# Last stage of a decoder kernel: scores and mask on four quarters of TensorE, one bank per head, with values, mask and scores at the head of TensorE's tick

### What is the reference?

```python
def local_attention(q, k, v):                 # per batch row b, head h; blocks of w = 32
    bq = q.reshape(b, h, nw, w, d)
    bk2, bv2 = (look(bk), look(bv))           # each block sees the one before it and itself
    mask = (it < jb) | (it > jb + w) | (jb == -1)
    sim = jnp.einsum('bhwie,bhwje->bhwij', bq, bk2) * QK_SCALE
    sim = jnp.where(mask, -jnp.finfo(sim.dtype).max, sim)
    attn = jax.nn.softmax(sim, -1)
    return jnp.einsum('bhwij,bhwje->bhwie', attn, bv2).reshape(b, h, n, d)

def attn_layer(x, Wqkv, qs, ksc, Wo):
    q, k, v = jnp.split(x @ Wqkv, 3, -1)      # 16 heads of 64
    q = l2norm(q) * qs; k = l2norm(k) * ksc   # then rotary tables with a scale on both
    ...
    return local_attention(q, k, v) @ Wo

def ffn_layer(x, g, bln, W1, b1, W2, b2):
    a, gate = jnp.split(layernorm(x) @ W1 + b1, 2, -1)
    return a * jax.nn.gelu(gate, approximate=False) @ W2 + b2

for i in range(6):                            # x is 4 x 256 x 128, float32
    x = attn_layer(shift_tokens(x), Wqkv[i], q_scale[i], k_scale[i], Wo[i]) + x
    x = ffn_layer(shift_tokens(x), ln_g[i], ln_b[i], W1[i], b1[i], W2[i], b2[i]) + x
```

### What does the change do?

TensorE's tick begins with the values of group s - 3, then mask and scores of group s, then the projections and the rest as before. The four blocks are laid on both halves of the partitions (blocks 0 and 1 on the lower, 2 and 3 on the upper), and each head has a bank of its own, 4 or 5, which all groups use; the scores so wait for the exponentials of the group before. Each score product keeps its 64 rows of the array by head and takes its 64 columns by block. The mask is four products of 64 rows instead of one of 128. ScalarE stores the heads' values under the index of the same tick; the layout of probabilities, maxima and mask follows.

```diff
--- before.py
+++ after.py
@@ -1980,7 +1980,7 @@
 
             def turned_from(w):
 
-                return (KEYS + DH) * w + (WINDOW, -WINDOW, 0, -WINDOW)[w]
+                return (KEYS + DH) * w - (WINDOW if w % 2 else 0)
 
             def until(eng, sig, count):
 
@@ -2000,11 +2000,8 @@
                 heads, v_bank = bank[:, 7, 0:N], bank[:, 7, :]
                 spare = bank[:, 2, :]
 
-                def score_bank(g):
-                    return bank[:, 4 + g % 2, 0:BLOCKS * KEYS]
-
                 def score_blocks(g):
-                    return score_bank(g).rearrange("p (w k) -> p w k", w=BLOCKS)
+                    return bank[:, 4:6, 0:2 * KEYS].rearrange("p h (r k) -> p h r k", r=2)
 
                 @block.sync
                 def _(sp):
@@ -2065,6 +2062,44 @@
                             pe.wait_ge(sig.sem, sig.at(0, count))
 
                     for s in TICKS:
+                        g = s - VALUES
+                        if 0 <= g < G:
+                            m, c = group(g)
+                            pe.wait_ge(moved.sem, moved.at(0, g + 1))
+                            if c % 4 == 0:
+
+                                j = g // 4
+                                pe.wait_ge(mid_in[j % 4].sem, mid_in[j % 4].at(j // 4, 2))
+
+                            until(pe, stored, g)
+                            until(pe, v_copied, values_in)
+                            given = flat_p[:, g % 3, :].rearrange("p (h r a q) -> p h r a q", h=2, r=2, a=2)
+                            for w0, w1_, r0, r1, a, own in ((0, 2, 0, 2, 0, vals[:, m % 3, 0, :]), (2, 3, 0, 1, 1, mid[:, m % 2, :]),
+                                                            (3, 4, 1, 2, 1, vals[:, m % 3, 1, :])):
+                                for h in range(2):
+                                    last = nc.tensor.matmul(heads[rows_of(h), w0 * QB:w1_ * QB], own[:, c * D + h * DH:c * D + (h + 1) * DH],
+                                                            given[:, h, r0:r1, a, :], start=True, stop=True)
+                            last.then_inc(summed.sem, 1)
+                        g = s
+                        if 0 <= g < G:
+                            until_copied(pe, g)
+
+                            until(pe, exped, g)
+                            for a in range(2):
+                                for h in range(2):
+                                    nc.tensor.matmul(bank[rows_of(a), 4 + h, 0:2 * KEYS], ident16[rows_of(h), rows_of(h)],
+                                                     window16[rows_of(h), a * 2 * KEYS:(a + 1) * 2 * KEYS], start=True, stop=False)
+                            for r in range(2):
+                                for a in range(2):
+                                    w = 2 * a + r
+                                    k0 = max(0, w * QB - WINDOW)
+                                    n = (w + 1) * QB - k0
+                                    for h in range(2):
+                                        last = nc.tensor.matmul(bank[rows_of(a), 4 + h, r * KEYS:r * KEYS + n],
+                                                                qk_T[rows_of(h), g % 2, 0, w * QB:(w + 1) * QB],
+                                                                qk_T[rows_of(h), g % 2, 1, k0:k0 + n],
+                                                                start=False, stop=(r == 1))
+                            last.then_inc(scored.sem, 1)
                         u = at_tick(s, PROJ, 2, S)
                         if u is not None:
                             m, c, t = step_of(u)
@@ -2089,26 +2124,11 @@
                             nc.tensor.matmul(qk_bank[1], own, w_qkv[:, INNER + c * BANK:INNER + (c + 1) * BANK],
                                              start=True, stop=True).then_inc(k_filled.sem, 1)
 
-                            until(pe, stored, min(G, s - VALUES))
+                            until(pe, stored, min(G, s - VALUES + 1))
                             until(pe, v_copied, u)
                             nc.tensor.matmul(v_bank, own, w_qkv[:, 2 * INNER + c * BANK:2 * INNER + (c + 1) * BANK],
                                              start=True, stop=True).then_inc(v_filled.sem, 1)
                             values_in = u + 1
-                        g = s
-                        if 0 <= g < G:
-                            until_copied(pe, g)
-
-                            until(pe, exped, g - 1)
-                            nc.tensor.matmul(score_bank(g), ident16[:, :], window16[:, :], start=True, stop=False)
-                            for w in range(BLOCKS):
-                                k0 = max(0, w * QB - WINDOW)
-                                first = w * KEYS + (WINDOW if w == 0 else 0)
-                                for h in range(2):
-                                    last = nc.tensor.matmul(bank[rows_of(h), 4 + g % 2, first:(w + 1) * KEYS],
-                                                            qk_T[rows_of(h), g % 2, 0, w * QB:(w + 1) * QB],
-                                                            qk_T[rows_of(h), g % 2, 1, k0:(w + 1) * QB],
-                                                            start=False, stop=(w == BLOCKS - 1))
-                            last.then_inc(scored.sem, 1)
                         g = s + TURN
                         if 0 <= g < G:
                             m, c = group(g)
@@ -2208,24 +2228,6 @@
                             last.then_inc(down_made.sem, 1)
                             held = [(down_added, n + 1)]
 
-                        g = s - VALUES
-                        if 0 <= g < G:
-                            m, c = group(g)
-                            pe.wait_ge(moved.sem, moved.at(0, g + 1))
-                            if c % 4 == 0:
-
-                                j = g // 4
-                                pe.wait_ge(mid_in[j % 4].sem, mid_in[j % 4].at(j // 4, 2))
-
-                            until(pe, stored, g)
-                            until(pe, v_copied, values_in)
-                            given = flat_p[:, g % 3, :].rearrange("p (w h q) -> p w h q", w=BLOCKS, h=2)
-                            for w0, w1_, own in ((0, 2, vals[:, m % 3, 0, :]), (2, 3, mid[:, m % 2, :]), (3, 4, vals[:, m % 3, 1, :])):
-                                for h in range(2):
-                                    last = nc.tensor.matmul(heads[rows_of(h), w0 * QB:w1_ * QB], own[:, c * D + h * DH:c * D + (h + 1) * DH],
-                                                            given[:, w0:w1_, h, :], start=True, stop=True)
-                            last.then_inc(summed.sem, 1)
-
                 @block.scalar
                 def _(act):
                     def square(u, s, filled):
@@ -2236,7 +2238,7 @@
                         nc.scalar.activation(squares[:, u % 2, s, :], qk_bank[s], ACT.Square).then_inc(squared.sem, 1)
 
                     for s in TICKS:
-                        g = s - VALUES - 1
+                        g = s - VALUES
                         if 0 <= g < G:
                             m, c = group(g)
                             act.wait_ge(summed.sem, summed.at(0, g + 1))
@@ -2269,7 +2271,7 @@
 
                             until(act, flipped, g - 2)
                             for w in range(BLOCKS):
-                                last = nc.scalar.activation(prob_blocks(g)[:, w, :], score_blocks(g)[:, w, :], ACT.Exp,
+                                last = nc.scalar.activation(prob_blocks(g)[:, w, :], score_blocks(g)[:, w // 2, w % 2, :], ACT.Exp,
                                                             bias=maxima[:, g % 4, w:w + 1], accum_out=sums[:, g % 4, w:w + 1])
                             last.then_inc(exped.sem, 1)
                         g = s + TURN
@@ -2405,7 +2407,8 @@
                         g = s
                         if 0 <= g < G:
                             dve.wait_ge(scored.sem, scored.at(0, g + 1))
-                            nc.vector.tensor_reduce(maxima[:, g % 4, :], score_blocks(g), AX.X, ALU.max, negate=True).then_inc(maxed.sem, 1)
+                            nc.vector.tensor_reduce(maxima[:, g % 4, :].rearrange("p (h r) -> p h r", h=2), score_blocks(g), AX.X, ALU.max,
+                                                    negate=True).then_inc(maxed.sem, 1)
                         n = at_tick(s, BOTH + 1, PER, JOBS)
                         if n is not None:
                             l, b = job(n)
@@ -2526,7 +2529,8 @@
     keep = np.stack([j <= i, j >= i], 1)
 
     key, row, blk = np.arange(KEYS)[None, None, :], (np.arange(P) % DH)[:, None, None], np.arange(4)[None, :, None]
-    keep_window = ((row <= key) & (key <= row + WINDOW) & ((blk > 0) | (key >= WINDOW))).reshape(P, 4 * KEYS)
+    behind = key - np.where(blk > 0, WINDOW, 0)
+    keep_window = ((row - WINDOW <= behind) & (behind <= row)).reshape(P, 4 * KEYS)
 
     def rotation(width):
```

### What does the profiler show before the change?

How to read it: one execution, slowest core, us unless ns; L and a number is a source line. 1 busy time by engine, 2 the same in 40 slices (tenths; PEclk the granted TensorE clock), 3 DMA queues, 4 the chain that set the end, 5 groups by cost and what they waited for, 6 DMA issues and landing times. The chain is left out here.

```text
span 2892.6 us, 56780 instructions
## 1 busy us (share of the span) xinstructions
PE 2589.2 (90%) x20009; PEld 1658.0 (57%) x20009; DVE 1775.8 (61%) x4074; ACT 1536.8 (53%) x4979; POOL 1363.5 (47%) x1981
## 2 busy tenths in 40 slices
PE   6999978898989979867499997899999999999997
PEld 3555545555646646545345554466666666666665
DVE  4566655545657745554645554777777777777773
ACT  1455535524747736532135553566666666666664
POOL 0444434302536614300014443877777777777772
PEclk8899988999989989988679998999999999999998
DMA  2000000010000000000000001010010101011000
GB/s 69 1 1 1 1 8 2 12 33 5 2 4 2 2 33 1 6 1 8 22 6 1 1 1 51 20 34 20 21 36 27 34 23 31 23 31 34 20 25 7
DMA packets 45706, 47.77 MB, mean 17 GB/s; under 512 B 11947, under 2 KB 31413, under 8 KB 45430
## 3 DMA queue, kind: packets, MB, share of 16 engines
q1 hardware_dynamic: 45430, 44.18, 5.5%
HBM read 31.05 MB, written 0.52 MB: 11 GB/s over the span
## 5 line engine op out<-in xcount | busy, mean ns | idle before, releaser
L1033 DVE TENSOR_REDUCE negmax<-scores 128x1 f32<-128x508 f32 (+4 forms) x512 | 212.5, 467 | 215.1 <-PE scores L918 183.9
L2272 ACT ACTIVATE net_probs<-bank,net_negmax 128x96 f32<-128x96 f32 x768 | 250.9, 339 | 172.8 <-DVE net_negmax L2408 172.6
L1013 POOL TENSOR_TENSOR l_xattn_probs<-l_xattn_probs,rowinv 128x512 f32<-128x512 f32 x128 | 130.3, 1039 | 421.3 <-DVE rowinv L1025 421.3
L1013 POOL TENSOR_TENSOR lora_probs<-lora_probs,rowinv 128x508 f32<-128x508 f32 (+1 forms) x256 | 149.5, 617 | 246.5 <-DVE rowinv L1025 246.5
L2334 POOL TENSOR_TENSOR net_probs<-net_probs,net_inverse 128x384 f32<-128x384 f32 x192 | 158.7, 827 | 216.8 <-DVE net_inverse L2404 216.8
L2408 DVE TENSOR_REDUCE net_negmax<-bank 128x4 f32<-128x384 f32 x192 | 106.3, 554 | 245.1 <-PE bank L2107 244.4
L2326 POOL TENSOR_TENSOR net_rope<-net_rope,net_sin_parts 128x512 f32<-128x512 f32 x192 | 244.0, 1271 | 7.6 <-DVE net_sin_parts L2378 7.6
L2347 POOL TENSOR_TENSOR net_rope<-net_rope,net_head_inv 128x512 f32<-128x512 f32 x192 | 201.2, 1048 | 7.5 <-POOL net_head_inv L1880 0.9
L124 DVE COPY turned<-flip 128x512 f32<-128x512 f32 (+3 forms) x280 | 163.0, 582 | 64.5 <-PE flip L945 52.6
L918 PE MATMUL scores<-kT,qM 64*128 64x512 f32 (+2 forms) x768 | 191.3, 575 | 5.9 <-ACT kT L122 2.4
L739 DVE TENSOR_REDUCE negmax<-scores 128x2 f32<-128x256 f32 (+2 forms) x192 | 157.6, 822 | 62.2 <-PE scores L647 35.5
(11 more groups left out here) (434 smaller groups left out, 6535.1 us busy)
## 6 DMA issues: line engine op xcount, KB each, us to landing
net_w_qkv<-in_L_ffn_Wqkv SPq DMA_DIRECT2D x12, 768.0 KB, 5.7
net_vals_between<-net_vals SPq DMA_DIRECT2D x48, 192.0 KB, 2.5
net_w_out<-in_L_ffn_Wo SPq DMA_DIRECT2D x6, 512.0 KB, 4.2
net_vals_between<-net_vals SPq DMA_DIRECT2D x48, 64.0 KB, 2.0
moe_w<-in_L_ffn_w13T SPq DMA_DIRECT2D x8, 256.0 KB, 2.8
net_w<-in_L_ffn_W SPq DMA_DIRECT2D x6, 341.0 KB
moe_w<-in_L_ffn_w2T SPq DMA_DIRECT2D x8, 128.0 KB, 2.3
ctx_tok<-in_ctx SPq DMA_DIRECT2D x1, 768.0 KB, 6.6
```

Source lines behind the costliest of these rows:

```text
L1013: last = nc.gpsimd.tensor_tensor(own, own, rowinv[:, u * tail + w:u * tail + w + 1].to_broadcast([P, k1 - k0]), ALU.mult)
L1033: last = nc.vector.tensor_reduce(negmax[:, u * tail + w:u * tail + w + 1], scores[:, 2 * qt + h, k0:k1], AX.X, ALU.max, negate=True)
L2272: last = nc.scalar.activation(prob_blocks(g)[:, w, :], score_blocks(g)[:, w, :], ACT.Exp, bias=maxima[:, g % 4, w:w + 1], accum_out=sums[: ...
```

### How fast was the old version?

| what | before |
|---|---|
| time, median of three | 2900.07 us |
| time of the profiled execution / its span | 2894.76 / 2892.6 us |
| busy over the span: PE, DVE, ACT, POOL | 90%, 61%, 53%, 47% |
| busy in 2250 to 2450 us (200 us of the last stage): PE, DVE, ACT, POOL | 191.81, 145.21, 132.73, 150.64 us |
| granted TensorE clock there | 1.00 of full speed |
| ACT square of q or k, 128x512, mean in 2000 to 2700 us | 599 ns |
| ACT copy of v, mean there | 597 ns |
| ACT copy of the turned q and k, mean there | 607 ns |
| chain: k projection of the tick after the output projection, in two jobs that follow each other | at 2323.40 and 2366.98 us (43.58 us apart) |
| chain: transposes of q, k / of probabilities; gates; values, each in one tick | 0.59 / 0.44; 0.86; 0.60 us |
| chain: output projection, once in a job | 3.57 us |

### Did it help?

Run time went up by 0.81%.

The changed kernel took 2920.84 us, the median of five runs (2917.94 to 2931.66), against 2900.07 us before. The ratio of the times is 1.0081, with a 95% interval from 1.0054 to 1.0107: slower by 0.8%. The execution profiled after is the one of 2931.66 us, with a span of 2929.5 us; it is the slowest of the five.

The account below looks back on a forecast made before the run. It took TensorE to set most of the order, with ScalarE, then VectorE and GpSimd, leading the rest of the chain. +1.4 us a job over 24 jobs gave +34, lowered to +25: 2925 us, range 2865 to 2960 (8 in 10).

Parts of the forecast that it names:

- Mask and scores go from 0.94 to about 0.5 us: On TensorE, four quarters at once cut mask and scores per tick, saving 0.4 us a tick if TensorE alone counted.
- An even tick cannot be shorter than 4.9 us, an odd one than 5.0: Least tick lengths: even through projection, square and four VectorE steps (4.9 us), odd through projections and ScalarE's copies and exponentials (5.0).
- a layer norm that ends 1.0 us sooner: Followed through one job, the layer norm was to end about 1.0 us sooner.
- a loss of 2.8 us in ticks 7 and 0: Followed through one job, ticks 7 and 0 were to lose about 2.8 us.
- an unchanged GELU stretch: The job's stretch with the GELU was to keep its length, no gain or loss.
- an unchanged tick of the output projection: This tick stays TensorE's, its gain cancelled by projections that used to run ahead of the wait: no net change.
- The total: Over 24 jobs, +1.4 us a job makes +34 us, lowered to +25 us because such a count tends to miss overlap.
- The wait of the scores for the exponentials of the group before: Added cost: one pair of score banks serves every tick, so scores(g+1) wait for the exponentials of g; no size alone.
- the values were said only to move across the tick's border: On TensorE, the values were to change place only across the tick's border; no cost was given.
- The way to the other side: Loops stay hidden, TensorE's busy share (over 95%) counts, half of 0.4 us on 192 ticks returns: 2860 us; faster had 0.30.

### Why the kernel became slower, and what of the forecast held

The forecast was 2925 us, in a range of 2865 to 2960, slower; 2920.84 us was measured.

**The cause of the outcome.** The change has two parts, a new layout of mask and scores and a new order in TensorE's tick, and they work against each other. The layout gains 1.90 us a job in the old order (2.71 in the new one): with the new layout and the old order the kernel took 2861.93 us and 41.68 us a job, against 43.58 before. The order costs 2.38 us a job on top of it (44.06 us), and 3.19 us on the old layout, where the new order took 2989.13 us and 46.77 us a job.

The order costs because of what stands ahead of the projections. TensorE's projections feed ScalarE's square and VectorE's two products, and VectorE ends its tick with two copies, of the flipped probabilities and, in every other tick, of the turned q and k. The values need the first copy and the scores the second. Before, the projections stood ahead of both, so they ran while VectorE was still copying. With values and scores ahead of them, the copy, the values or scores, the projection, the square, the products and the next copy form a ring that is gone through once a tick. From the projection of tick 0 to that of tick 1 it was 4.47 us before (2338.67 to 2343.14) and is 4.87 us now (2366.06 to 2370.93), although mask and scores fell from 0.94 to 0.54 us.

Each half of the move closes a ring by itself. With the scores alone put back behind the projections the kernel took 2934.59 us; there the ring is the copy, values, both projections, scores and VectorE's maximum, products and copy, 5.57 us in an odd tick. With the values alone put back at the tail it took 2919.49 us; there the scores wait for the turned copy. With projections first, then scores, then values, it took 2875.39 us.

**Mask and scores go from 0.94 to about 0.5 us.** Right: 0.21 + 0.33 = 0.54 us. The Trainium skill, "TensorEngine Tiling (Array Packing)", section "Tiling Modes", says that an array of 64x64 tiles gives four that work independently; the trace agrees, with the score products' 0.78 us down to 0.33 us. The same page, "PSUM Bottleneck", warns that tiling does not speed up the emptying of PSUM; the trace agrees here too, as the reads of the score banks kept their length (VectorE's maximum 553 ns before and 546 after, one exponential of ScalarE 339 and 343 in 2000 to 2700 us).

**An even tick cannot be shorter than 4.9 us, an odd one than 5.0.** Right in size, and in part in path. The even tick was put together from scores, projection, square and four VectorE steps, the last of them the turned copy. In the changed kernel's chain the mask starts at 2365.45 us in tick 0 and at 2370.39 us in tick 1, 4.94 us, but the chain leaves VectorE at the flipped copy and ends with TensorE's values (0.67 us), which the forecast had taken as merely moved. The odd tick was put together over ScalarE: scores, both projections, copy of v, exponentials, turned copy. In tick 1 this runs from 2370.39 to 2375.26 us, 4.9 us.

**One job, stretch by stretch.** The forecast named a layer norm that ends 1.0 us sooner, a loss of 2.8 us in ticks 7 and 0, an unchanged GELU stretch and an unchanged tick of the output projection, and gave their sum as +1.4 us a job. The terms as named add up to +1.8 us; what took off the 0.4 us is not said. The chains of the two kernels at the borders of these stretches, before and then after:

```profile
2319.22 3.57 PE bank L2140 x32
...
2331.77 0.04 DVE net_ln_shift L2398
...
2338.67 1.05 PE bank L2080 x2
...
2348.01 0.49 ACT net_qk_T L122
...
2354.47 0.28 ACT net_rope L122
...
2362.80 3.57 PE bank L2140 x32
```

```profile
2345.11 3.57 PE bank L2160 x32
...
2356.57 0.16 DVE net_ln_shift L2400
...
2374.77 0.49 ACT net_qk_T L122
...
2381.23 0.14 issue
...
2389.17 3.57 PE bank L2160 x32
```

- From the output projection to the last step of the layer norm: 12.55 us before, 11.46 after. The 1.0 us sooner was right (1.1).
- From there to ScalarE's turned copy of tick 1: 16.24 us before, 18.20 after, a loss of 2.0 us where the forecast had 2.8. This is the term that was mis-sized. Part of it may be that whole durations were added up, 4 x 0.68 us on VectorE, while neighbours there start 0.60 us apart; that would be 0.3 us by an estimate from these rows, and the rest stays open, since the forecast does not say how the 2.8 us were counted.
- The GELU stretch, from there to the end of the next exponentials: 6.46 us before and after. Right.
- The last stretch, to the next output projection: 8.33 us before, 7.94 after. It gained 0.4 us where the forecast had none.

The sum is -1.1 + 2.0 + 0 - 0.4 = +0.5 us (44.06 - 43.58 = +0.48), against a forecast of +1.4.

**The total.** Here the forecast was lucky in part. +0.48 us over 24 jobs is only 12 us, and the forecast of +25 us came near the measured +20.8 us for a second reason that it did not have. In five of the 21 steady jobs of the profiled execution TensorE's granted clock falls to half, 1.2 GHz (0.55 of full speed over 3.80 us in the one looked at), behind a wait of 1.95 us for VectorE's copy; such a job lasts 1.6 us longer, 8 us in all. Before, no steady job shows it. The two and a few hundredths in some other jobs give 18.3 us over these 21 jobs. The profiled execution has 18.6 us more outside them: 9.0 us ahead of the stage's first projection, in code that the change doesn't touch, 7.1 us up to the first output projection and 2.5 us at the end. It was the slowest of five, so these are not to be read as the change's own, and how much of the median's 20.8 us the clock makes was not measured by itself.

**Two parts of the reasoning were incomplete.** The wait of the scores for the exponentials of the group before, on the one pair of banks, was named first among what is added. It is small. In the new layout and old order it does not occur in 2000 to 2700 us, and that kernel gains 1.25%. In the changed kernel it occurs once a job, in tick 3 behind the GELU (us in total, times, longest):

```profile
PE bank L2080 <- DVE net_probs_turned L124: 64.5, 63, 2.0
PE bank L2090 <- ACT net_probs L2274: 3.4, 16, 0.2
```

It stands on the chain there, so it may make up to 0.2 us of the 0.48 us a job; no run takes it away by itself. And the values were said only to move across the tick's border; put ahead of the projections by themselves they cost at least as much as the scores do (44.75 us a job against 44.05).

**The way to the other side**, that TensorE's busy share is what counts (2860 us), is what the layout does when the order is left alone: 2861.93 us. For the kernel that was forecast it did not come true.

### What carries over to other kernels?

In a software pipeline over engines with fixed orders, put at the head of an engine's tick what needs nothing from the others' present tick, and behind it what waits for their last copies. A product that waits closes a ring if the work queued behind it is what feeds the engine it waits for. Change layout and order in separate steps: here a gain of 1.25% from the layout was hidden by an order that cost more. And undoing one half of a move proves little when either half closes the ring; undo both, and look at which wait took over.

### What did the runs show of the hardware?

All four quarters of 64x64 ran the 16 passes of the scores in 0.33 us, against 0.78 us on two quarters, so more than twice as fast. The mask gained nothing from it: 0.16 us as one product of 128 rows, 0.21 us as four of 64.

Neighbouring instructions of VectorE overlap: products and copies of 0.68 us (128x512, out of PSUM) start 0.60 us apart, so a run of them is shorter than the sum of its durations.

Equal jobs do not all get an equal clock. In the changed kernel each job has the same wait of 1.95 us for VectorE's copy behind the layer norm, in one job with the granted clock at half behind it (0.55 over 3.80 us) and in the next at full speed. The products of the values right behind that wait take 1.08 us in the one and 0.67 us in the other:

```profile
2313.41 1.08 PE bank L2080 x12
...
2359.10 0.67 PE bank L2080 x12
```

All five kernels tried besides have such jobs too, two to seven of 21. The longest wait of TensorE in their steady jobs is 1.5 to 2.1 us; in the kernel before it is 1.1 us, and no steady job there has a stretch of half clock. Why it meets some of these equal jobs and not the others, no run shows.
